# Four fused attention layers: loops written out, and one feed-forward as three rounded products

### Which function is being tuned?

```python
def _L1_xattn_ref(x, media, media_mask, ln_q_g, ln_q_b, Wq, Wkv, Wo, attn_gate, ln_ff_g, ln_ff_b, W1, W2, ff_gate):
    ...
    x = x + jnp.tanh(attn_gate) * attn_out
    h = layernorm(x, ln_ff_g, ln_ff_b)
    h = jax.nn.gelu(h @ W1, approximate=False) @ W2      # W1: 256 x 1024, W2: 1024 x 256
    x = x + jnp.tanh(ff_gate) * h
    return x

x = _L0_xattn_ref(x, ctx_1024, mask_BxS_ik0, pos_1xS, ...)
x = _L1_xattn_ref(x, ctx_1024, mask_BxS2_bk0, ...)
x = _L2_xattn_ref(x, ctx_1024, ...)
x = _L3_xattn_ref(x, ctx_1024, ...)
```

### What does the change do?

Every `Fori` loop becomes a Python loop, so that each batch has instructions of its own with constants in place of registers. In the tail of layer 1, W1 and W2 are split once into a rounded part (ScalarE copy) and a rest (GpSimd subtraction); the normalised input is split on VectorE for each batch; the hidden values are split in four steps a batch (ScalarE copy, GpSimd subtraction). Each product becomes three. `down` waits for the split of each pair of hidden tiles rather than for all of them. The variance's square on GpSimd moves ahead of the splits of the batch before. In the memory phase the buffers of batches 2 and 3 are allocated only when that phase starts, so that the new tiles fit.

```diff
@@ -61,14 +61,10 @@
 def batches(eng, ahead, main):
 
     ahead(0, 0)
-    with eng.Fori(0, B // 2 - 1) as i:
-        ahead(i * 2 + 1, 1)
-        main(i * 2, 0)
-        ahead(i * 2 + 2, 0)
-        main(i * 2 + 1, 1)
-    ahead(B - 1, 1)
-    main(B - 2, 0)
-    main(B - 1, 1)
+    for b in range(B):
+        if b + 1 < B:
+            ahead(b + 1, (b + 1) % 2)
+        main(b, b % 2)
 
 
 def first(b):
@@ -246,10 +242,9 @@
         with nc.Block() as block:
             @block.sync
             def _(sp):
-                with sp.Fori(0, B // 2 - 1) as i:
-                    for p in range(2):
-                        sp.wait_ge(x_free, i * 2 + p + 3)
-                        sp.dma_start(x[:, p], src["x_t"][i * 2 + p + 2]).then_inc(x_ready[p], 16)
+                for b in range(2, B):
+                    sp.wait_ge(x_free, b + 1)
+                    sp.dma_start(x[:, b % 2], src["x_t"][b]).then_inc(x_ready[b % 2], 16)
                 ahead_.wait_stored(sp, 0)
                 ahead_.heads(sp, 0, slice(0, NP), ahead_.first_loaded)
                 ahead_.values(sp, 0)
@@ -413,11 +408,8 @@
             else:
                 step((b, p, g, b * per + g), None)
 
-    with eng.Fori(0, B // 2 - 1) as i:
-        batch(i * 2, 0)
-        batch(i * 2 + 1, 1)
-    batch(B - 2, 0)
-    batch(B - 1, 1, last=True)
+    for b in range(B):
+        batch(b, b % 2, last=b == B - 1)
 
 
 def each_unit(per, ahead, step):
@@ -2414,6 +2406,12 @@
         xs, xn = ph.sb("xs", [P, DC, S]), ph.sb("xn", [P, 2, DC, S])
         ln, rs = ph.sb("ln", [P, S]), ph.sb("rs", [P, S])
         hid, x5, pr = ph.sb("hid", [P, KH, S]), ph.sb("x5", [P, 2, DC, S]), ph.sb("pr", [P, 2, S])
+        w1_hi, w2_hi = ph.sb("w1_hi", [P, DC, FF1], F32R), ph.sb("w2_hi", [P, KH, D], F32R)
+        w1_lo, w2_lo = ph.sb("w1_lo", [P, DC, FF1], F32R), ph.sb("w2_lo", [P, KH, D], F32R)
+        xn_hi, xn_lo = ph.sb("xn_hi", [P, DC, S], F32R), ph.sb("xn_lo", [P, DC, S], F32R)
+        hid_hi, hid_lo = ph.sb("hid_hi", [P, KH, S], F32R), ph.sb("hid_lo", [P, KH, S], F32R)
+        weights_hi, w1_split, w2_split = (ph.sem(n) for n in ("weights_hi", "w1_split", "w2_split"))
+        xn_made, xn_rounded, hid_rounded, hid_split = (ph.sem(n) for n in ("xn_made", "xn_rounded", "hid_rounded", "hid_split"))
         in_ps, out_ps, at_ps, stat_ps, pr_ps = (
             ph.banks("in", 3), ph.banks("out", 1)[0], ph.banks("at", 1)[0], ph.banks("stat", 1)[0], ph.banks("pr", 1)[0])
         wa_ready, loaded = early.wa_ready, early.loaded
@@ -2468,10 +2466,26 @@
 
             @block.gpsimd
             def _(pool):
-                for b in range(B):
+                def square(b):
                     pool.wait_ge(xc_ready, b + 1)
                     wait(pool, var_ready, b)
                     nc.gpsimd.tensor_tensor(sq[:], xc[:], xc[:], ALU.mult).then_inc(sq_ready, 1)
+
+                def rest_of_hidden(b, m):
+                    pair = slice(2 * m, 2 * m + 2)
+                    pool.wait_ge(hid_rounded, b * NH_ + m + 1)
+                    nc.gpsimd.tensor_tensor(hid_lo[:, pair], hid[:, pair], hid_hi[:, pair], ALU.subtract).then_inc(hid_split, 1)
+
+                pool.wait_ge(weights_hi, 1)
+                nc.gpsimd.tensor_tensor(w1_lo[:], w1[:], w1_hi[:], ALU.subtract).then_inc(w1_split, 1)
+                square(0)
+                pool.wait_ge(weights_hi, 2)
+                nc.gpsimd.tensor_tensor(w2_lo[:], w2[:], w2_hi[:], ALU.subtract).then_inc(w2_split, 1)
+                for b in range(B):
+                    if b + 1 < B:
+                        square(b + 1)
+                    for m in range(NH_):
+                        rest_of_hidden(b, m)
                 ahead_.round_first(nc, pool, c)
 
             @block.scalar
@@ -2484,6 +2498,10 @@
                     nc.scalar.activation(hid[:, 2 * m:2 * m + 2], in_ps[n % 3][:].rearrange("p (m s) -> p m s", m=2), ACT.Gelu
                                          ).then_inc(hid_ready, 1)
 
+                def round_hidden(b, m):
+                    act.wait_ge(hid_ready, b * NH_ + m + 1)
+                    nc.scalar.activation(hid_hi[:, 2 * m:2 * m + 2], hid[:, 2 * m:2 * m + 2], ACT.Copy).then_inc(hid_rounded, 1)
+
                 def inverse(b):
                     act.wait_ge(var_ready, b + 1)
                     nc.scalar.activation(ln[:], stat_ps[:, S:2 * S], ACT.Ln, bias=c["eps5"][:, 0:1]).then_inc(ln_ready, 1)
@@ -2496,11 +2514,17 @@
                     wait(act, q_stored[b % 2], b // 2 * 16)
                     nc.scalar.activation(pr[:, b % 2], pr_ps[:, 0:S], ACT.Copy).then_inc(pr_copied, 1)
 
+                for hi, raw, ready in ((w1_hi, w1, w1_ready), (w2_hi, w2, w2_ready)):
+                    act.wait_ge(ready, 16)
+                    nc.scalar.activation(hi[:], raw[:], ACT.Copy).then_inc(weights_hi, 1)
                 inverse(0)
                 for j in range(B + 1):
                     if batch(j) is not None:
-                        for m in range(NH_):
+                        hidden(j, 0)
+                        for m in range(1, NH_):
                             hidden(j, m)
+                            round_hidden(j, m - 1)
+                        round_hidden(j, NH_ - 1)
                     if batch(j + 1) is not None:
                         inverse(j + 1)
                     if batch(j - 1) is not None:
@@ -2528,10 +2552,14 @@
                         last = nc.vector.scalar_tensor_tensor(xs[:, k], xc[:, k], c["ln_ff_g"][:, k:k + 1], rs[:], ALU.mult, ALU.mult)
                     last.then_inc(xs_ready, 1)
                     dve.wait_ge(xs_ready, b + 1)
-                    wait(dve, in_ready, (b - 1) * NH_)
+                    wait(dve, in_ready, b * NH_)
                     for k in range(DC):
                         last = nc.vector.tensor_scalar(xn[:, b % 2, k], xs[:, k], c["ln_ff_b"][:, k:k + 1], None, ALU.add)
-                    last.then_inc(xn_ready, 1)
+                    last.then_inc(xn_made, 1)
+                    dve.wait_ge(xn_made, b + 1)
+                    nc.vector.tensor_copy(xn_hi[:], xn[:, b % 2]).then_inc(xn_rounded, 1)
+                    dve.wait_ge(xn_rounded, b + 1)
+                    nc.vector.tensor_tensor(xn_lo[:], xn[:, b % 2], xn_hi[:], ALU.subtract).then_inc(xn_ready, 1)
 
                 def output(b):
                     dve.wait_ge(down_ready, b + 1)
@@ -2555,6 +2583,11 @@
 
             @block.tensor
             def _(pe):
+                def three_products(out, hi, lo, by_hi, by_lo, opens, closes):
+                    nc.tensor.matmul(out, hi, by_hi, start=opens, stop=False)
+                    nc.tensor.matmul(out, hi, by_lo, start=False, stop=False)
+                    return nc.tensor.matmul(out, lo, by_hi, start=False, stop=closes)
+
                 def attend(b):
                     if b == 0:
                         pe.wait_ge(wa_ready, 16)
@@ -2584,24 +2617,26 @@
                     if m == 0:
                         pe.wait_ge(xn_ready, b + 1)
                         if b == 0:
-                            pe.wait_ge(w1_ready, 16)
+                            pe.wait_ge(w1_split, 1)
                     wait(pe, hid_ready, n - 2)
                     for h in range(2):
-                        t = 2 * m + h
+                        cols = slice((2 * m + h) * P, (2 * m + h + 1) * P)
                         for k in range(DC):
-                            last = nc.tensor.matmul(in_ps[n % 3][:, h * S:(h + 1) * S], w1[:, k, t * P:(t + 1) * P], xn[:, b % 2, k],
-                                                    start=(k == 0), stop=(k == DC - 1))
+                            last = three_products(in_ps[n % 3][:, h * S:(h + 1) * S], w1_hi[:, k, cols], w1_lo[:, k, cols],
+                                                  xn_hi[:, k], xn_lo[:, k], k == 0, k == DC - 1)
                     last.then_inc(in_ready, 1)
 
                 def down(b):
                     if b == 0:
-                        pe.wait_ge(w2_ready, 16)
-                    pe.wait_ge(hid_ready, (b + 1) * NH_)
+                        pe.wait_ge(w2_split, 1)
                     wait(pe, x5_ready, b)
                     for m in range(DC):
+                        cols = slice(m * P, (m + 1) * P)
                         for k in range(KH):
-                            last = nc.tensor.matmul(out_ps[:, m * S:(m + 1) * S], w2[:, k, m * P:(m + 1) * P], hid[:, k],
-                                                    start=(k == 0), stop=(k == KH - 1))
+                            if m == 0 and k % 2 == 0:
+                                pe.wait_ge(hid_split, b * NH_ + k // 2 + 1)
+                            last = three_products(out_ps[:, m * S:(m + 1) * S], w2_hi[:, k, cols], w2_lo[:, k, cols],
+                                                  hid_hi[:, k], hid_lo[:, k], k == 0, k == KH - 1)
                     last.then_inc(down_ready, 1)
 
                 def project(b):
@@ -2641,12 +2676,21 @@
 
```

(29 more changed lines are left out.)

### What did one profiled run look like?

The page is one execution under the profiler, slowest core; times in us unless marked ns, Lnnn a source line. Parts: engine busy times, 40 slices in busy tenths (PEclk is TensorE's granted clock), DMA queues, the critical chain, the costliest instruction groups (busy, mean ns, idle before and its releaser), DMA issues. The chain is left out here.

```text
span 3546.5 us, 74028 instructions
## 1 busy us (share of the span) xinstructions
PE 3285.9 (93%) x25176; PEld 2373.6 (67%) x25176; DVE 1968.1 (55%) x3261; ACT 1833.2 (52%) x3374; POOL 1571.9 (44%) x1421
## 2 busy tenths in 40 slices
PE   7798799898999889998999999999999998999997
PEld 5655644444444378876777777777777776878886
DVE  4465577777777545545655556555555552114544
ACT  2254267676777623335656566556565663323342
POOL 3213022221122111114887788877887884014554
PEclk9899899999999999999999999999999999999998
DMA  4785300000000032221000101010001003210200
GB/s 121 176 125 111 101 7 16 19 16 19 16 18 26 18 131 112 102 93 52 17 32 14 33 14 35 14 33 14 32 29 46 13 15 130 85 67 1 100 7 12
DMA packets 74753, 179.38 MB, mean 51 GB/s; under 512 B 14721, under 2 KB 44929, under 8 KB 68481
## 3 DMA queue, kind: packets, MB, share of 16 engines
q1 hardware_dynamic: 70240, 161.81, 15.3%
q0 software_dynamic: 4128, 12.60, 1.4%
HBM read 115.09 MB, written 59.26 MB: 49 GB/s over the span
## 5 line engine op out<-in xcount | busy, mean ns | idle before, releaser
L1812 DVE TENSOR_REDUCE cross_partmax<-cross_r 128x1 f32<-128x400 f32 (+1 forms) x1024 | 541.9, 570 | 433.2 <-PE cross_r L1897 416.8
L1656 POOL TENSOR_TENSOR cross_acc<-cross_acc,cross_probs 128x512 f32<-128x512 f32 x448 | 573.8, 1281 | 70.0 <-ACT cross_probs L1721 33.4
L1256 DVE TENSOR_REDUCE cross_partmax<-cross_m 128x2 f32<-128x800 f32 (+1 forms) x512 | 497.1, 991 | 182.4 <-PE cross_m L1359 181.4
L1721 ACT ACTIVATE cross_probs<-cross_s,cross_bias 128x512 f32<-128x512 f32 x576 | 354.3, 686 | 355.0 <-PE cross_s L1927 339.0
L1167 ACT ACTIVATE cross_probs<-cross_s 128x512 f32<-128x512 f32 (+1 forms) x832 | 453.2, 595 | 148.4 <-PE cross_s L1379 147.9
L1656 POOL TENSOR_TENSOR cross_acc<-cross_acc,cross_w 128x512 f32<-128x512 f32 (+1 forms) x256 | 327.6, 1280 | 25.4 <-ACT cross_w L1721 1.0
L1106 POOL TENSOR_TENSOR cross_diag<-c_ident,cross_negmax 128x256 fp32r<-128x256 f32 x128 | 75.8, 613 | 495.4 <-DVE cross_negmax L1264 495.4
L1921 PE MATMUL cross_s<-cross_q_hi,cross_k_hi 64*128 64x256 f32 (+1 forms) x1664 | 257.5, 300 | 21.6 <-ACT cross_probs L1721 20.6
L1390 PE MATMUL cross_av<-cross_probs,cross_v 128*32 128x256 f32 (+1 forms) x3328 | 267.7, 393 | 10.1 <-ACT cross_probs L1167 8.7
L1940 PE MATMUL cross_av<-cross_probs,cross_v 128*64 128x256 f32 x2304 | 276.7, 385 | 0.0
L1359 PE MATMUL cross_m<-cross_ks,cross_qd 64*128 64x400 f32 (+1 forms) x1024 | 210.0, 415 | 43.5 <-DVE cross_partmax L1256 35.3
(11 more groups left out here) (304 smaller groups left out, 6891.6 us busy)
## 6 DMA issues: line engine op xcount, KB each, us to landing
d_masked_ctx<-tail_ctx_split SPq DMA_DIRECT2D x8, 1602.0 KB, 5.3
d_self_qk<-selfproj_qk_split POOLq DMA_DIRECT2D x32, 256.0 KB, 5.5
self_qs<-d_self_qk SPq DMA_DIRECT2D x64, 128.0 KB, 8.7
self_ks<-d_self_qk SPq DMA_DIRECT2D x64, 128.0 KB, 9.3
d_cross<-tail_pr SPq DMA_DIRECT2D x8, 1024.0 KB, 4.6
cross_qp<-d_cross SPq DMA_DIRECT2D x64, 128.0 KB, 2.3
d_cross<-cross_out SPq DMA_DIRECT2D x64, 128.0 KB, 1.8
tail_attn<-d_cross SPq DMA_DIRECT2D x8, 1024.0 KB, 5.4
```

The lines of the kernel that those rows point to most:

```text
L1256: nc.vector.tensor_reduce(partmax[:, :, jt // 2, jt % 2, i:i + 1], m_pair(sets[q], w), AX.X, ALU.max).then_inc(maxed, 1)
L1656: nc.gpsimd.tensor_tensor(acc[0:w, g % 2], left, prob(t)[0:w], ALU.add).then_inc(added, 1)
L1721: nc.scalar.activation(prob(t)[0:w], src_, ACT.Exp, scale=XHD ** -0.5, bias=bias[0:w, p, t:t + 1]).then_inc(probs_ready, 1)
L1812: nc.vector.tensor_reduce(partmax[:, m, i:i + 1], r_ps[banks[q]][:, 0:KCH[i][1]], AX.X, ALU.max).then_inc(maxed, 1)
```

### How fast was the old version?

| | us |
|---|---|
| time, median of 3 runs | 3548.72 (3547.68 to 3569.73) |
| the profiled execution's own time | 3548.34 |
| its span in the trace | 3546.5 |
| TensorE busy | 3285.9 (93%), 25176 instructions |
| VectorE / ScalarE / GpSimd busy | 1968.1 / 1833.2 / 1571.9 |
| first `hidden` product of layer 1's tail starts at | 2995.7 |
| its last `hidden` product starts at | 3157.9 |
| mean granted TensorE clock (share of full) | 0.972 |

### What did the forecast say?

The prediction took TensorE to bound the kernel wherever the change acts. From 3549 us it took 30 for loops and 22 for feed-forward products, added 2 for splits: 3499, called 3497 us, range 3460 to 3535.

### What happened to the run time?

The edit saved 1.6% of the run time.

The kernel took 3499.16 us (median of 4 runs, 3489.59 to 3501.04) against 3548.2 us before (median of 4, 3541.56 to 3569.73): 49.0 us less by the medians. The ratio is 0.9843, 95% interval 0.9817 to 0.9868, about 56 us. The profiled execution is the fastest of the four, 3489.59 us with a span of 3487.8, so the traces differ by 58.7 us. The kernel before itself varies by 28 us from run to run, so a few microseconds between two whole traces say little.

What follows compares the result with a forecast made beforehand.

Steps and rivals of the forecast that it cites:

- The pace between the jumps of the second cross attention: Second cross attention, looped batches: looped control costs TensorE about 0.73 us in 40, 18 us over roughly 1000 us.
- The jumps of the second cross attention: Second cross attention, two jumps back: 3 us idle and 2 us of clock at a jump, 10 us for both.
- The first cross attention: First cross attention: two jumps at 3 us each, 6 us; of all loop savings 30 of 34 us kept.
- The feed-forward: Its two products: 768 rounded instructions at 0.12 us, 92 us in place of 114, 22 us less.
- the splits of the hidden values: Feed-forward: they run beside the products and show only at the first and last batch, plus 2 us.
- The rival: Both attentions: freshly fetched code stalls TensorE 5 us a batch, rounded products 0.144 us; about 3590 us; slower by over 1%: 0.05.

### Why was the prediction right, and where its steps were off?

**The total.** 3497 us was forecast, 3499.16 measured, against 3548.2 before: 49 us less by the medians, 56 by the ratio. The main cause is the loops: with the loops alone written out the kernel went from 3555.63 to 3511.75 us (ratio 0.9879, interval 0.9854 to 0.9903), with the feed-forward alone changed from 3555.63 to 3538.59 (0.9957). By these ratios the loops are 43 us and the feed-forward is 15; the forecast had 30 and 20 net. That the total came out within 3 us is partly luck: the two terms were off in opposite directions, and the sum was 3499 before it was called 3497.

**The pace between the jumps of the second cross attention** was read as 18 us, from 0.73 us of idle TensorE in every 40. The reading was right and the size nearly: with ScalarE's program alone written out that attention was 14.2 us shorter. The forecast named "looped control" without an engine. It isn't TensorE's: with TensorE's program alone written out TensorE was still busy 39.16 of 40 us. It is ScalarE's exponential, which began 0.49 us after the start of the last score product rather than 0.32, because it computed the register values of two more waits after the scores had arrived. TensorE, with two sets of score banks, waited about 0.2 us for it twice a unit. With only the order of those waits changed and all loops kept, the start was 0.33 us, TensorE was busy 39.8 of 40, and the attention was 10.9 us shorter.

**The jumps of the second cross attention** were put at 10 us for two, 3 us of idle and 2 us of low clock each. Before, TensorE paused 2.8 and 2.4 us at them, and the granted clock of the stretches behind them was 0.91, 0.95 and 0.97. With TensorE's program alone written out, its pace unchanged, the attention was 10.2 us shorter. The number matches by luck: only 3.1 us of it were idle time (32.1 us before, 29.0 then), because ScalarE's own jump is 2.6 us long and TensorE still waited up to 2.2 us for it. The rest is clock, which was now 1.00 throughout: the shares that were missing before, 0.09, 0.05, 0.03 and 0.04 of 40 us each, make about 8 us, an estimate. The last of the four doesn't belong to a jump but to a wait of 3.0 us for VectorE's cast of the query. With all engines' loops gone the idle time fell to 9.8 us, which is 8.1 less than with ScalarE's program alone written out. The gains of the two engines alone, 14.2 and 10.2, make 24.4 of the 26.6 us, but they hold different amounts of clock.

**The first cross attention** is the step that failed. The forecast gave it 6 us for two jumps and nothing for its pace between them, and then kept only 30 of 34 us, arguing that other engines limit it. It gave 15.8 us, 15.0 with the loops alone. The jumps' size was right: TensorE's two pauses there were 3.3 and 3.5 us. The argument took the wrong side: other engines do limit it, and their loops went too. TensorE's waits in 450 to 1200 (total us, times, longest), before:

```profile
PE cross_m L1359 <- DVE cross_partmax L1256: 30.0, 54, 0.9
PE cross_av L1390 <- ACT cross_probs L1167: 7.6, 47, 0.2
PE cross_s L1379 <- issue: 6.8, 2, 3.5
```

and with the loops alone written out:

```profile
PE cross_m L1351 <- DVE cross_partmax L1248: 25.7, 30, 0.9
...
PE cross_av L1382 <- ACT cross_probs L1159: 0.5, 1, 0.5
```

The pause of 6.8 us at the two jumps is gone, the wait for ScalarE's exponential fell from 7.6 to 0.5, and the largest wait for VectorE's maxima from 30.0 in 54 times to 25.7 in 30. TensorE's idle time in the whole attention fell from 67.9 to 55.6 us. With TensorE's program alone written out the pause of 6.8 us was gone and the maxima were at 25.7 us already, the idle time was 62.7 us, and the attention 2.9 us shorter; its clock was lower in that trace (0.87 and 0.91 in the stretches of 40 us from 640 and 840, 0.96 in both before), which hides some of the gain. With ScalarE's alone the wait for the exponential was gone and the idle time 64.7 us, but the attention as long as before (783.4 us). Two traces in which nothing of this attention was changed, one with only the feed-forward new and one with only the waits of the second attention reordered, had 788.2 and 785.9 us against 783.4, so 2.9 us isn't clear of the spread. Neither engine's program gives the 15 us alone. VectorE's and GpSimd's weren't tried alone, and how the 15 us split stays open.

**The feed-forward.** The forecast took 22 us less for the products and 2 us more for the splits of the hidden values. Its estimate of 0.12 us for a rounded product was exact. The plain side was mis-sized: such an instruction was taken as 0.22 us from busy time by count, 114 us in all, and its spacing is 0.216. 512 x 0.216 = 111 us against 768 x 0.12 = 92 us is 18 to 19 us, not 22. Waits do take about 2 us of it, but mostly another wait than the one named: TensorE's wait for the split inputs is 4.2 us after against 2.6 before, where VectorE has to split them first, and the split of the hidden values costs only 0.5 us. That leaves about 16 us. The tail took 190.5 and 190.8 us in the two traces with the rounded products, and 206.3 to 207.2 in the five experiments' traces with the plain ones, which is that size; the 14.1 us between the first two traces came from the kernel before having had a tail of 204.6. About half of the 2 us by which that is shorter is clock: in all the other traces it falls a second time for 3.4 us early in the tail (0.89 over 2950 to 2965 with the loops alone written out), and in this one it was 1.00 there. That the splits of the hidden values hide behind the products held: GpSimd's subtractions, 40.6 us in all, cost TensorE those 0.5 us.

**The rival**, that written-out code fetched for every batch would stall TensorE and end at 3590 us, didn't come: the second attention ran at 39.74 to 39.94 of 40 us in nearly every stretch, with less code moved (4.22 MB against 4.97) and 66017 instructions against 74028. The dip it was argued from is that wait of 3.0 us for VectorE's cast of the query, there before and after. Its 3590 also doesn't follow from its terms: 5 us for each of 16 batches, 3 us from the feed-forward, 2 us for the splits and the 30 us of the loops make 3598.

### What carries over to other kernels?

Where a loop with registers feeds a tightly coupled pair of engines, look at the small waits that recur at a fixed place, 0.2 us twice in 21 us here. Each is tiny, and all together they were 14 us. Wait for what arrives last in the last place: that alone gave 10 us of 3553 (interval 4 to 16) without writing any loop out. When an argument says "other engines limit this stage", ask whether the change touches those engines too.

### What did the runs show of the hardware?

- A jump back of a long loop body made TensorE pause 2.8 and 2.4 us in the second attention and 3.3 and 3.5 us in the first, and ScalarE 2.6 us, each on its own instruction stream.
- In the kernel before, TensorE's granted clock fell from 2.4 to 1.2 GHz for a few microseconds right behind such a pause: after the 2.8 us it was 0.50 over the 6 us from 1978, and 1.00 again from 1985. It doesn't fall each time. With TensorE's program alone written out it paused 2.2 us at that jump and the clock stayed at 1.00, while the stretches with the jumps of the first attention showed 0.87 and 0.91. The same wait of 3.1 us for VectorE's cast of the query went with 0.91 in the 40 us around it with the loops alone written out and with 1.00 in the kernel after.
- An exponential behind a wait and two more register waits started 0.17 us later than behind constants, and 0.16 us of it went with the order of the waits. The Trainium skill ("Advanced Engine Details and Errata", Sequencer Loop) says that a sequencer reads one instruction after another, puts engine instructions, with their waits, into a queue, and runs control instructions itself in microcode. The traces don't show that queue. What they show, 0.49 us with the scores waited for first and 0.33 with them last, agrees in that such work costs time only where it stands behind the last wait to be met.
- Three rounded products of 256 columns take 0.36 us and one plain float32 product 0.43 us, with a weight load for every instruction in both.
